# A language model tower on one core: the attention's last two tiles side by side, a reordered prelude, row parts at two places, and a share of 640 columns for GpSimd

## What was changed

- The outputs o of tiles 30 and 31 are computed in the same iteration: that of tile 30 goes to the bank that held K and V, that of tile 31 to the bank of o, and their squares and sums follow each other. No state is made for these two tiles, and the warming matmuls stand at one iteration where they stood at three.
- Row parts (the split of the gathered rows of A into three bfloat16 parts) are made at two places of an iteration, and in the prelude row 0 is split by itself.
- The prelude is reordered: clears and copies of B go to ScalarE, the factor 2 of B is applied where h is made, the scale of Wo is taken from the maxima of Wo and of norm_w, and Wo times norm_w is made later. GpSimd gathers row 0 of both tables first, makes the causal mask later, and issues some gathers one iteration later.
- GpSimd's share is 640 of 1536 columns, in all halves, with a buffer of its own.

```diff
-        SHARE = HALF // 3
-        share_gate = gate_hi[:].rearrange("p k n -> p (k n)").bitcast(F32)[:, 0:SHARE]
+        SHARE = 5 * HALF // 12
+        share_gate = sb("share_gate", [P, SHARE])[:]
...
+        def state_due(g, c):
+            return due(g, c) and not (fixed(g) and GT * g + c >= TILES - B)
+        def state_wait(eng, s, g, c):
+            tile_wait(eng, s, g, min(c, TILES - B - 1 - GT * g) if fixed(g) else c)
+        def chunk_bank(g, c):
+            return kv_bank if is_tile(g, c, TILES - 2) else lo_bank
...
-            def constants():
+            pool.memset(minus_half[:], -0.5).then_inc(consts_ready, 1)
+            def causal_mask():
                 link(pool.memset(causal, 1.0))
-                link(pool.affine_select(out=causal.rearrange("p (n t) -> p n t", t=P),
...
-                pool.wait_ge(rings_cleared, 3)
-                pool.memset(minus_half[:], -0.5).then_inc(consts_ready, 1)
+                pool.affine_select(out=causal.rearrange("p (n t) -> p n t", t=P),
+                                   in_=causal.rearrange("p (n t) -> p n t", t=P),
+                                   compare_op=ALU.is_ge, fill=0.0, base=0, pattern=[[0, 2 * NG], [1, P]],
+                                   channel_multiplier=-1).then_inc(causal_ready, 1)
...
             pool.wait_ge(idx_ready, 1)
             lora_slots(0)
+            pool.tensor_copy(idx_slot[:].unsqueeze(2), idx_by_slot[:, :, 0:1]).then_inc(slot_ready, GT)
             pool.wait_ge(lora_slots_ready, 1)
-            gather_lora(range(GT))
-            pool.tensor_copy(idx_slot[:].unsqueeze(2), idx_by_slot[:, :, 0:1]).then_inc(slot_ready, GT)
+            gather_lora([0])
             pool.wait_ge(slot_ready, GT)
             gather(0)
+            gather_lora((1, 2, 3))
             gather(1)
-            constants()
...
+                def norm_of_o(c):
+                    tile_wait(pool, sumsq_ready, g, c)
+                    if next_rows:
...
+                next_rows = u == 1 and due(g, 0) and due(g, 2 * GT)
+                if is_tile(g, u, TILES):
+                    norm_of_o(u - 2)
...
                 if fixed(g) and GT * g + u == 0:
-                    gather_lora((2, 3))
+                    gather_lora((0, 1, 2))
                     gather(3)
-                if fetch:
+                elif fixed(g) and GT * g + u == 1:
+                    gather_lora([3])
+                    gather(0)
+                    gather(1)
+                elif fetch:
                     gather(u)
...
-                if due(g, c):
+                if state_due(g, c):
...
-                if due(g, c):
-                    tile_wait(pool, sumsq_ready, g, c)
-                    if next_rows:
...
+                if is_tile(g, u, TILES):
+                    norm_of_o(u - 1)
+                elif due(g, c) and not is_tile(g, c, TILES - 1):
+                    norm_of_o(c)
                 if fixed(g) and GT * g + u == -1:
+                    causal_mask()
                     gather(2)
                     lora_slots(1)
                     pool.wait_ge(lora_slots_ready, 2)
-                    gather_lora((0, 1))
...
-            for c in range(HALVES - 1):
+            for c in range(HALVES):
...
-            act.wait_ge(consts_ready, 1)
-            def high_weights():
+            act.wait_ge(lora_b_loaded, 16)
+            copy(lora_b_stack[0:32, :], top_half(lora_b2[0:32, :])).then_inc(lora_b_ready, 1)
+            for cleared, value in ((state, 0.0), (state_new, 0.0), (v_ring, 1.0)):
+                flat = cleared.rearrange("p a b c -> p (a b c)")
+                copy(flat, ones[:, 0:1].to_broadcast([P, flat.shape[1]]), value).then_inc(rings_cleared, 1)
+            for n, rows in ((1, slice(32, 64)), (3, slice(64, 96))):
+                act.wait_ge(lora_b_rest, n)
+                copy(lora_b_stack[rows, :], top_half(lora_b2[rows, :])).then_inc(lora_b_ready, 1)
...
                 if fixed(g) and GT * g + u == -1:
-                    high_weights()
+                    high_weights(ATTN_W_ORDER[:3])
+                    act.wait_ge(rings_cleared, 3)
...
+                def square(c):
+                    tile_wait(act, o_done, g, c)
+                    act.activation(squares[:, c % 2], chunk_bank(g, c)[:, 0:H * DV].rearrange(
+                        "p (h d) -> p h d", h=H), ACT.Square).then_inc(squares_ready, 1)
+                if is_tile(g, u, TILES):
+                    square(u - 2)
...
-                if due(g, c):
+                if state_due(g, c):
...
+                if due(g, c) and not (fixed(g) and GT * g + c >= TILES - 2):
+                    square(c)
...
+                if fixed(g) and GT * g + u == 0:
+                    high_weights(ATTN_W_ORDER[3:])
...
+                if is_tile(g, u, TILES):
+                    square(u - 1)
...
-            act.wait_ge(share_ready, HALVES - 1)
...
+            def part_first_row():
+                dve.wait_ge(lora_gathered[0], 16)
+                part_rows(0, slice(0, 1), first_rest_ready)
+                part_rest(0, slice(0, 1), first_rest_ready, first_row_parted)
+            def part_lora(n):
+                first = 1 if fixed(n) and n == 0 else 0
+                for u in range(first, GT):
+                    dve.wait_ge(lora_gathered[u], n * 16 + 16)
+                part_rows(n, slice(first, GT), lora_rest_ready)
+            def part_lora_rest(n):
+                part_rest(n, slice(1 if fixed(n) and n == 0 else 0, GT), lora_rest_ready, lora_parted)
+            def largest_weight(n):
+                dve.wait_ge(attn_w_loaded[n], 16)
+                dve.tensor_reduce(maxima[:, n:n + 1], attn_nat[:, n], AX.XY, ALU.max, apply_absolute_value=True)
...
-            scale_lora_b()
-            for n in range(3):
-                dve.wait_ge(attn_w_loaded[n], 16)
-            dve.tensor_reduce(maxima[:, 0:3], attn_nat[:, 0:3], AX.XY, ALU.max, apply_absolute_value=True)
-            dve.wait_ge(attn_w_turned, 4)
+            largest_weight(Q)
+            dve.wait_ge(lora_b_loaded, 16)
...
+            largest_weight(K)
+            dve.wait_ge(lora_b_rest, 2)
+            dve.tensor_tensor(lora_b2[rest_2, :], lora_b2[rest_2, :], top_half(lora_b2[rest_2, :]),
+                              ALU.subtract).then_inc(lora_b_rest, 1)
+            largest_weight(V)
+            largest_weight(O)
             dve.wait_ge(norm_loaded, 16)
-            dve.tensor_scalar(wo_normed, banks[3].rearrange("p (k n) -> p k n", k=KD), norm_col, None, ALU.mult
-                              ).then_inc(wo_normed_ready, 1)
-            dve.wait_ge(wo_normed_ready, 1)
-            dve.tensor_reduce(maxima[:, 3:4], wo_normed, AX.XY, ALU.max, apply_absolute_value=True
+            dve.tensor_reduce(maxima[:, NORM:NORM + 1], norm_col, AX.X, ALU.max, apply_absolute_value=True
                               ).then_inc(maxima_ready, 1)
-            pick_largest(4, turn_bank)
             dve.wait_ge(pads_ready, 1)
-            part_lora(0)
...
+            part_first_row()
+            pick_largest(5, lo_bank)
...
+            def attn_scales():
+                dve.wait_ge(top_spread, 1)
+                powers_of_two(lo_bank[:, 0:5], 2.0**-50, TO_F16_ATTN, attn_maxima_read).then_inc(attn_scales_ready, 1)
+            def attn_scales_back():
+                dve.wait_ge(attn_scales_ready, 1)
+                link(powers_back(FROM_F16_ATTN, 1.0 / NORMED_TO_F16))
+                for s, once in ((TO_F16_ATTN, 2.0**-14), (FROM_F16_ATTN, 2.0**14 * NORMED_TO_F16)):
+                    last = dve.tensor_scalar(s[:, O:O + 1], s[:, O:O + 1], s[:, NORM:NORM + 1], once, ALU.mult, ALU.mult)
+                last.then_inc(attn_scales_ready, 1)
+            attn_scales()
...
+            def norm_wo():
+                dve.wait_ge(attn_w_turned, 4)
+                dve.tensor_scalar(wo_normed, banks[3].rearrange("p (k n) -> p k n", k=KD), norm_col, None, ALU.mult
+                                  ).then_inc(wo_normed_ready, 1)
...
+            def sum_of_squares(g, c):
+                tile_wait(dve, squares_ready, g, c)
+                one_more = squares[:, c % 2, :, DH:DV]
+                dve.tensor_scalar(one_more, one_more, 1.0, NORM_EPS * DH, ALU.max, ALU.mult
+                                  ).then_inc(squares_clipped, 1)
+                tile_wait(dve, squares_clipped, g, c)
...
+                if i == TILES:
+                    tile_wait(dve, scores_done, g, u - 1)
+                    mask_scores(0)
                 c = u - 3
...
+                if i == TILES:
+                    mask_scores(1)
+                    sum_of_squares(g, u - 2)
                 norm_variances(g, u)
                 if i == -1:
-                    low_attn_weights((1, 2))
+                    low_attn_weights((K,))
+                if i == 1:
+                    low_attn_weights((O,))
...
                 c = u - 1
-                if due(g, c):
+                if due(g, c) and i != TILES:
```

(108 more changed lines are left out.)

123 lines of the change are left out of this document (46 added, 77 removed).

## What the kernel has to compute

```python
h = base_weight[x] + (lora_A[x] @ lora_B) * 2.0
n = layernorm(h)
q, k, v = n @ Wq.T, n @ Wk.T, n @ Wv.T          # 8 heads of 32
# linear attention by chunks: o = q @ state + tril(q @ k.T) @ v ; state += k.T @ v
# z = cumsum(k) over the sequence
o = o / maximum(abs(sum(q * z)), 1.0)
o = o * rsqrt(mean(o * o) + 1e-5) * norm_w      # per head
h = h + o @ Wo.T
n2 = layernorm(h)
x = act_qdq(n2)                                 # one scale from the maximum of the whole tensor
up, gate = act_qdq(x @ qdq4(w_up).T), act_qdq(x @ qdq4(w_gate).T)
gate = act_qdq(gate * u16(sigmoid(gate)))
h = h + act_qdq(gate * up) @ qdq4(w_down).T
```

## Where the time went without the edit

| | |
|---|---|
| time, median of 3 runs | 573.71 us (572.27 to 574.28) |
| the profiled execution | 573.21 us, span 571.4 us |
| PE busy | 522.9 us, 92% |
| DVE busy | 430.2 us, 75% |
| ACT busy | 376.7 us, 66% |
| POOL busy | 217.1 us, 38% |
| chain that ended last | PE 63%, DVE 15%, issue 10%, POOL 7%, ACT 4% |

### Its profile

One profiled execution on the slowest core, in us unless ns is written; L12 is line 12 of the kernel. 1 busy time (PEld: TensorE's weight loads), 2 busy tenths in 40 slices (PEclk: granted clock), 3 DMA queues, 4 the chain that ended last, 5 costly groups with the idle time before them and its releaser, 6 DMA issues.

```text
span 571.4 us, 12108 instructions
## 1 busy us (share of the span) xinstructions
PE 522.9 (92%) x3943; PEld 347.3 (61%) x3943; DVE 430.2 (75%) x854; ACT 376.7 (66%) x730; POOL 217.1 (38%) x259
## 2 busy tenths in 40 slices
PE   3689999999999998998689999999998999899997
PEld 2367787778787887886434444443333444368886
DVE  7668888888888888887534555699998999925542
ACT  1446666767676766554446566899993977599770
POOL 6566677777776775444200000255551000000000
PEclk9999999999999999999989999999999999999999
DMA  3511111111111110100000000000000000023533
GB/s 101 176 39 39 31 38 30 38 37 37 37 37 28 37 37 31 30 20 20 18 2 0 1 0 0 1 0 0 0 0 1 1 0 0 0 75 111 171 125 108
DMA packets 18993, 20.86 MB, mean 37 GB/s; under 512 B 2704, under 2 KB 17680, under 8 KB 18960
## 3 DMA queue, kind: packets, MB, share of 16 engines
q1 hardware_dynamic: 16160, 16.01, 8.5%
q0 software_dynamic: 2560, 4.33, 3.1%
q10 hardware_dynamic: 240, 0.10, 0.1%
HBM read 12.04 MB, written 8.39 MB: 36 GB/s over the span
## 4 chain that ended last, share of the span: by engine, by line
PE 63%; DVE 15%; issue 10%; POOL 7%; ACT 4%; DVEq 1%; DMA 0%; POOLq 0%; ACTq 0%
PE side_ps L1632 7%; PE scores_ps L1566 3%; PE scores_ps L1700 3%; PE scores_ps L1705 3%; PE scores_ps L1701 3%; PE side_ps L1700 3%; PE side_ps L1701 3%; PE side_ps L1705 3%; POOL big L675 3%; PE side_ps L1677 2%; PE side_ps L1526 2%; PE side_ps L1584 2%; PE side_ps L1789 2%; PE side_ps L1617 2%; PE side_ps L1788 2%
## 5 line engine op out<-in xcount | busy, mean ns | idle before, releaser
L681 ACT ACTIVATE big<-side_ps 32x66 f32<-32x66 f32 (+4 forms) x265 | 81.1, 320 | 58.7 <-PE side_ps L1584 15.6
L681 ACT ACTIVATE quant<-big,scales 128x1536 int16<-128x1536 f32 (+3 forms) x52 | 75.7, 1464 | 13.2 <-DVE scales L980 13.2
L643 POOL TENSOR_TENSOR onorm<-sumsq,minus_half 128x8 f32<-128x8 f32 x32 | 53.3, 1667 | 32.6 <-DVE sumsq L1250 32.6
L1632 PE MATMUL side_ps<-big 128*128 128x33 f32 x512 | 59.8, 272 | 0.0
L1632 PEld LDWEIGHTS side_ps<-big 128*128 128x128 f32 x512 | 59.7, 192 | 0.0
L1329 DVE TENSOR_REDUCE absmax<-big 128x1 f32<-128x1536 f32 (+1 forms) x32 | 55.9, 1749 | 2.5 <-DVE big L1389 1.6
L681 ACT ACTIVATE big<-side_ps,scales 128x256 f32<-128x256 f32 x96 | 38.6, 472 | 26.4 <-PE side_ps L1526 25.7
L1216 DVE TENSOR_TENSOR big<-scores_ps,xregion 128x512 f32<-128x512 f32 x64 | 43.6, 682 | 0.6 <-PE scores_ps L1566 0.6
L668 POOL TENSOR_SCALAR gate_hi<-quant 128x512 f32<-128x512 int16 x15 | 9.3, 618 | 81.2 <-ACT quant L681 79.0
L1700 PE MATMUL scores_ps<-xregion,up_hi 128*128 (+1 forms) x96 | 36.5, 380 | 3.6 <-DVE up_absmax L1336 2.3
L1700 PE MATMUL side_ps<-xregion,up_hi 128*128 (+1 forms) x96 | 36.5, 380 | 2.8 <-DVE up_absmax L1336 2.8
(11 more groups left out here) (187 smaller groups left out, 1399.9 us busy)
## 6 DMA issues: line engine op xcount, KB each, us to landing
h_kept<-big SPq DMA_DIRECT2D x32, 128.0 KB
xregion<-h_kept SPq DMA_DIRECT2D x8, 512.0 KB, 4.0
out_h<-xregion SPq DMA_DIRECT2D x16, 256.0 KB, 2.3
xregion<-in_L_ffn_w_up SPq DMA_DIRECT2D x1, 768.0 KB, 5.2
xregion<-in_L_ffn_w_gate SPq DMA_DIRECT2D x1, 768.0 KB, 7.1
xregion<-in_L_ffn_w_down SPq DMA_DIRECT2D x1, 768.0 KB, 8.8
big<-in_L_tok_lora_A,lora_slot POOLq DMA_INDIRECT x32, 2.4
big<-in_L_tok_base_weight,idx_slot POOLq DMA_INDIRECT x32, 2.8
```

The costliest lines, as they stand in the source:

```text
L643: pool.tensor_tensor(onorm[:, c % 2], sumsq[:, c % 2], minus_half[:], ALU.pow).then_inc(onorm_ready, 1)
L681: return act.activation(dst, src, ACT.Copy, scale=scale)
L1632: last = pe.matmul(lo_bank[:, h * DV:(h + 1) * DV], probs[:, c % 2, h % HG, h // HG], v_ring[:, c % GT, h], start=False, stop=(h == H - 1) ...
```

## Timing with the edit

New time over old: 0.9966, so close to no change.

The changed kernel takes 570.94 us (median of 17 runs, 569.17 to 572.24), the kernel before 572.04 us beside it. The ratio is 0.9966 with a 95% interval of 0.9954 to 0.9977: 0.34% faster, about 2 us, where 11 us were forecast.

A forecast was written before the change was run, and what follows sets the result against it. It took VectorE's preparation, then GpSimd's gathers, to bound the start, TensorE the steady part, and ScalarE to be as full as VectorE in SiLU: 4.5 + 1 + 5 + 0.5 = 11 us, 573.7 to 562.5 us, range 556 to 569.

The forecast's parts named there:

- The end of the attention: Last two tiles' outputs: computing them side by side, with weights' low parts still to be made, gains 5 us.
- the second loses most of that 7.8 us round: Attention's end: outputs ready at 264.70 and 272.52 us; side by side, the second saves most of the 7.8 us between.
- losing case: Whole kernel: stretched VectorE operations, lower clock entering the gate stage, freed waits becoming other waits: 576 us; slower 0.03.
- The start: Prelude: VectorE keeps about 9 us of 14.2 us, tile 0 starts 4 to 5 us sooner; 4.5 us taken.
- The two gathers moved away: GpSimd before tile 2's norm: two of thirteen earlier gathers move behind it, 2.5 us at 1.25 us each.
- The steady part: Attention's middle, TensorE busy 49.2 of 50 us: splitting the row parts gives back perhaps 1 us.
- The SiLU stage: VectorE's smaller share saves time, but ScalarE is just as full and the last half waits for GpSimd: 0.5 us.
- the 2.3 us counted over 15: SiLU stage: 896 instead of 1024 columns on VectorE save 0.15 us a half, 2.3 us over 15 halves.
- the 0.4 us a half of the losing case: SiLU stage: longer GpSimd operations stretch VectorE's beside them by 0.4 us a half, 6 us in all.

The follow-up runs named there:

- both edits of the end: The changed kernel with warming matmuls again in two late attention iterations and the two GpSimd powers exchanged: 568.75 us, ratio 0.9923 to the kernel before.

## Review

### Why the prediction was wrong

The main cause of the small gain is that computing the last two outputs side by side gave nothing, where 5 us were counted: with the old end put back and all else changed, the kernel took 569.6 us against 570.9 us. The direction was right (ratio 0.9966); the size, 2 us for 11, was wrong, most of all in two terms of the sum. VectorE is the engine that makes the low parts of the weights and normalises the outputs; "output of tile n" is the time at which it normalises that output. The scale of x, on VectorE too, ends the attention, and the gate stage lasts from there to the scale of gate.

**The end of the attention, forecast 5 us gained: gained nothing.** The step that failed was "the second loses most of that 7.8 us round". The round counted was that of an output, but by the traces the rounds are not paced by outputs alone: each also turns and splits three parts of the MLP's weights and projects one tile, in every engine's fixed order, and there are as many of them as before. Tile 31's output was squared 10.1 us earlier (262.38 us against 272.52 us) and normalised 1.9 us earlier (274.90 us against 276.77 us), while the kernel as a whole had come 4.4 us earlier to the output of tile 29. From there to the output of tile 31 took 18.2 us against 15.6 us before. With the old end put back the kernel was not slower: ratio 0.9937 (0.9912 to 0.9961) against 0.9966 (0.9954 to 0.9977). Of the six traces with outputs side by side none is shorter here than the kernel before (us, one trace each):

| kernel | output 29 to 30 | 30 to 31 | 31 to the scale of x | sum | gate stage |
|---|---|---|---|---|---|
| before | 7.82 | 7.81 | 9.32 | 24.95 | 73.0 |
| changed | 9.80 | 8.37 | 10.15 | 28.32 | 71.3 |
| changed, old end put back | 7.82 | 10.45 | 10.20 | 28.47 | 71.3 |
| changed, more warming at the end | 9.80 | 7.59 | 10.17 | 27.56 | 71.3 |
| changed, two powers exchanged | 8.25 | 8.12 | 9.29 | 25.66 | 71.3 |
| changed, both edits of the end | 8.80 | 7.73 | 9.61 | 26.14 | 71.9 |
| changed, warming at the start | 10.55 | 8.12 | 9.29 | 27.96 | 73.0 |
| changed, first maxima moved | 10.68 | 8.27 | 9.82 | 28.77 | 71.3 |

Two things made the new rounds longer. The first is an order: on GpSimd the power of tile 30's norm (1.64 us), needed only 6 us later, stood ahead of a power of 0.55 us whose operands were ready, and with it of the projection of tile 29 and the next weights' turn. With only these two exchanged, the first round fell from 9.80 to 8.25 us and the kernel took 568.0 us, ratio 0.9915 (0.9895 to 0.9936) against 0.9966 (0.9954 to 0.9977). This one is shown by a run, and the clock is no rival to it: with more warming the first round was at full clock and took 9.80 us all the same. The second is TensorE's clock: TensorE idled once for 3.0 us (264 to 267 us), the granted clock fell to 0.50, and six matmuls took 1.49 us instead of 0.82 us. With warming matmuls put back at the end, the round from the output of tile 30 to that of tile 31 took 7.59 us instead of 8.37 us. That the removal of the warming is what made the clock fall is not shown: with the old end and its warming back, the clock also fell, to 0.50 from 268 to 274 us, behind waits of 1.7 us at most. By the records of all runs the changed kernel spends more time at the lower level, with a mean granted clock of 0.981 (median of 17 runs) against 0.994 for the kernel before (median of 13). Up to about 0.006 of such a difference can be the record's alone. That is an estimate from the eight traces (half of some 7 us, of 568 us): three show the lower level from about 12 to 19 us and the other five 1.00, though in both kinds the first matmuls of 512 columns, between 16 and 22 us, started 0.43 us apart, and 0.21 us apart at full clock.

The prediction had named the lower clock, but as a cost at the start of the gate stage and only in its losing case. There it was the other way: the kernel before had a clock of 0.60 and 0.54 from 290 to 294 us, the changed one 1.00, and so the gate stage gave 1.7 us back (73.0 us from scale to scale before, 71.3 us after). From the output of tile 29 to the scale of gate the two kernels thus took 98.0 and 99.6 us. Why the clock falls in one of these places and not in the other is open; with warming at the start it fell in both.

**The start, forecast 4.5 us: 4.7 us at the first row, 1.9 us or less by the first output.** The first half of the step held: the first row was turned at 8.92 us, where VectorE was to keep about 9 us of preparation, and h of tile 0 was made at 10.77 us instead of 15.51 us. Then the lead shrank in three places. Row 1's parts, taken off VectorE's first path, were made only after the norm of tile 0, and TensorE, which turns row 1 (14.60 us) ahead of the normalised rows of tile 0, turned those at 15.43 us instead of 18.63 us: 3.2 us of lead. The two gathers moved away, counted as 2.5 us of help, gave nothing, since GpSimd had been waiting for VectorE there already: 1.37 us ahead of the norm of tile 1 before, 4.68 us after. The norm of tile 2 still waits behind four gathers, as the prediction had read, and came 2.8 us sooner (26.63 us against 29.45 us). Last, the first maxima of the MLP's weights (1.7 us on VectorE), which the change moved one iteration later, stood ahead of the low part that TensorE waited for, and 1.9 us were left at the output of tile 0 (38.48 us against 40.38 us). Moving them behind the row parts did not help: 572.4 us, ratio 1.0000 (0.9978 to 1.0022). The row parts had to wait 0.9 us for gathered rows and the next tile's h was 1.7 us later.

And the 1.9 us are a good case: in four other traces with this start the same output came at 39.51 to 41.06 us, each with a granted clock of 0.50 to 0.53 between 30 and 32 us. TensorE had been idle for about three quarters of 26 to 28 us in all of them, but as much in the changed kernel's trace, where the clock stayed at 1.00; so what made it fall is not shown. With warming matmuls in those waits the clock stayed at 1.00 from 22 to 40 us and the output came at 38.31 us, yet the kernel took 571.4 us, ratio 0.9984 (0.9968 to 1.0001), and in its trace the gate stage lost 1.7 us to a low clock. So holding the clock at one place was not enough to save time.

**The steady part, forecast 1 us: 2.5 us.** The term was too small; the mechanism fits, though no run put the row parts alone back. TensorE's waits for VectorE's low part, one in each group of four tiles, fell from 6.5 us to 2.6 us in all once the row parts stood at two places, and TensorE was busy for 49.81 of the 50 us from 100 to 150 us instead of 49.20. From the output of tile 0 to that of tile 29 took 220.8 us before, 218.3 us after, 218.3 to 218.6 us in five of the six other traces with this change, and 219.6 us in the one with the first maxima moved, where the clock was low from 38 to 44 us.

**The SiLU stage, forecast 0.5 us: 1.0 us.** VectorE's product took 1.08 us instead of 1.22 us, and the distance from one maximum of up to the next fell from 4.46 us to 4.33 us: all that the product saved. The term was too small because ScalarE, 30.00 of 30 us busy before and 29.91 after, did not hold the halves back; VectorE set their pace in both kernels, its operations following each other without a gap. The saving came only in the ten or so halves that VectorE paces, 1.3 us of the 2.3 us counted over 15, and the same 1.3 us stand in all seven traces with the larger share. Of that, 0.3 us were lost in the last half, which now waits for GpSimd, as foreseen. GpSimd's longer operations did not stretch VectorE's by the 0.4 us a half of the losing case: the maxima beside them took 1.75 us before and after.

The traces' own sum is 1.9 + 2.5 - 3.4 + 1.7 + 1.0 = 3.7 us, and the two profiled executions are 3.7 us apart (573.21 and 569.48 us). Against the forecast 11 us the end is 8.4 us short and the start 2.6 us; the other places give 3.7 us more than was counted. The medians are closer, 1.1 us, and the ratio of all runs says 2 us: the profiled run of the changed kernel was one of its fastest, with the clock at 1.00 from 22 to 40 us, and that of the kernel before was 1.2 us above its median.

### What to carry to other kernels

Before counting a removed round as saved, list everything else that the round carries in every engine's fixed order (here the weights' parts and one projection); here what remained set the length, and nothing was gained. When work is pulled forward, look at what now stands ahead of a short operation whose operands are ready: one exchange of 1.64 us and 0.55 us was worth 3 us here, where the side by side computing itself gave nothing. An operation taken off one engine's first path can hold up the next engine one step later, and work taken from an engine that was waiting gives nothing. A change that opens waits on TensorE has to be priced with the granted clock of the stretch behind them, from more than one run.

### What the runs showed of the hardware

- The granted clock of the same code differs from trace to trace, and its low stretches move when something ahead of them does. With one and the same code up to there, the clock stayed at 1.00 from 22 to 40 us in one trace, was low for 3 to 4 us between 28 and 34 us in three, and for about 7 us between 28 and 38 us in one; the output of tile 0 came at 38.5 us in the first and at 39.5 to 41.1 us in the others. Kept warm at the start, the kernel had it low in the gate stage too. The Trainium skill, page "TensorE: Matmul & The Clock Gate", section "What's actually happening", says that where the clock rises at a kernel's start varies between runs of one kernel; these traces, one of each kernel, show such a spread in where it falls and comes back.
- The granted clock on record can miss a low stretch. In five of eight traces it stands at 1.00 from the start to 26 us and beyond, though their first matmuls of 512 columns, between 16 and 22 us, started 0.43 us apart and later ones 0.21 us apart. In the other three the same matmuls started 0.43 us apart too, and there the record shows the lower level, 0.50.
- Warming matmuls did not guarantee the clock: 3, 4 and 4 of them held it in one trace at the attention's end and not in another of the same end with a different start (28.5 us against 25.0 us from the output of tile 29 to the scale of x).
- A power of 128x8 elements took GpSimd 1.64 us and one of 128x1 0.55 us; with the short one first the kernel took 568.0 us instead of 570.9 us.
